# The low half of f2 in a mixture-of-experts stage: made by VectorE behind the first y_lo pieces, not by GpSimd behind the gathers

**Profiler page.** How to read it: one execution, slowest core, us unless ns; L and a number is a source line. 1 busy time by engine, 2 the same in 40 slices (tenths; PEclk the granted TensorE clock), 3 DMA queues, 4 the chain that set the end, 5 groups by cost and what they waited for, 6 DMA issues and landing times. The chain is left out here.

```text
span 1677.5 us, 47696 instructions
## 1 busy us (share of the span) xinstructions
PE 1551.2 (92%) x16246; PEld 1319.2 (79%) x16247; DVE 1310.5 (78%) x2920; ACT 1086.2 (65%) x2284; POOL 948.7 (57%) x1585
## 2 busy tenths in 40 slices
PE   4999999999999999999999999996439999999997
PEld 3788888888888888888888888875337787777776
DVE  7988888888888888888888888773866656666553
ACT  3777777767777777777777777673007654576643
POOL 5856565565655656565565655552115756766663
PEclk9999999999999999999999999998559999999999
DMA  4001010010101101011010110000302433332322
GB/s 163 21 11 40 28 39 28 27 40 28 39 28 30 37 28 39 28 33 35 28 39 28 36 31 27 31 24 30 110 20 71 84 75 84 95 92 66 77 51 26
DMA packets 56726, 77.35 MB, mean 46 GB/s; under 512 B 8160, under 2 KB 50272, under 8 KB 54496
## 3 DMA queue, kind: packets, MB, share of 16 engines
q1 hardware_dynamic: 44256, 57.58, 10.6%
q0 software_dynamic: 12288, 17.05, 6.2%
HBM read 49.17 MB, written 25.43 MB: 44 GB/s over the span
## 5 line engine op out<-in xcount | busy, mean ns | idle before, releaser
L339 POOL TENSOR_TENSOR prob<-prob,p_inv 128x512 f32<-128x512 f32 x128 | 135.4, 1059 | 392.1 <-DVE p_inv L497 392.1
L771 PE MATMUL bank<-w_hi,h_hi 128*128 128x512 f32 x768 | 330.4, 430 | 7.4 <-POOL w_lo L299 3.2
L771 PE MATMUL bank<-w_lo,h_hi 128*128 128x512 f32 x768 | 305.7, 398 | 0.0
L771 PE MATMUL bank<-w_hi,h_lo 128*128 128x512 f32 x768 | 305.2, 397 | 0.0
L351 POOL TENSOR_TENSOR raw<-raw,rstd 128x512 f32<-128x512 f32 x256 | 263.7, 1062 | 5.0
L668 ACT COPY pT<-bank 64x256 f32<-64x256 f32 x512 | 188.0, 367 | 48.2 <-PE bank L827 42.0
L1224 DVE TENSOR_TENSOR y_lo<-y,y_hi 128x512 fp32r<-128x512 f32 x128 | 134.8, 1071 | 74.0 <-ACT y_hi L1316 74.0
L649 ACT ACTIVATE sq<-raw 128x512 f32<-128x512 f32 x256 | 160.8, 628 | 42.1 <-DVE ss L468 25.4
L460 DVE COPY raw<-bank 128x512 f32<-128x512 f32 x256 | 175.1, 685 | 14.9 <-PE bank L771 12.8
L771 PEld LDWEIGHTS bank<-w_hi,h_hi 128*128 128x128 f32 x768 | 145.8, 190 | 39.9 <-issue 4.0
L771 PEld LDWEIGHTS bank<-w_hi,h_lo 128*128 128x128 f32 x768 | 145.4, 189 | 34.9
(11 more groups left out here) (166 smaller groups left out, 3976.1 us busy)
## 6 DMA issues: line engine op xcount, KB each, us to landing
tokx<-row SPq DMA_DIRECT2D x64, 132.0 KB, 1.8
xs<-in_x SPq DMA_DIRECT2D x64, 128.0 KB, 2.1
xr<-in_x SPq DMA_DIRECT2D x64, 128.0 KB, 2.2
out_x<-tok SPq DMA_DIRECT2D x64, 128.0 KB, 2.0
f_raw<-in_fc1T SPq DMA_DIRECT2D x8, 1024.0 KB
f_raw<-in_fc2T SPq DMA_DIRECT2D x8, 1024.0 KB, 4.8
raw<-in_wqkvT SPq DMA_DIRECT2D x4, 512.0 KB, 6.0
v_sb<-in_wqkvT SPq DMA_DIRECT2D x2, 512.0 KB, 7.9
```

The lines of the kernel that those rows point to most:

```text
L339: nc.gpsimd.tensor_tensor(part, part, p_inv[:, half, :].unsqueeze(2).broadcast_to((P, HB, SEQ)), ALU.mult).then_inc(prob_done, 1)
L771: last = nc.tensor.matmul(qkv_bank[b % 3][:], hh[:, r, k, :], ww[:, k, cut], start=n == 0, stop=n == 3 * KD - 1)
```

**Timings so far.**

| what | value |
|---|---|
| time, median of 3 runs | 1681.54 us (1681.41 to 1682.68) |
| profiled execution: time | 1679.32 us |
| profiled execution: span | 1677.5 us |
| PE busy | 1551.2 us (92%) |
| DVE busy | 1310.5 us (78%) |
| ACT busy | 1086.2 us (65%) |
| POOL busy | 948.7 us (57%) |

**Task.**

```python
tok = x.reshape(-1, d)
gate = jax.nn.softmax(tok @ Wgate.T, axis=-1)
vals, idx = jax.lax.top_k(gate.T, bs // E)
idx_flat, w = idx.T.reshape(-1), vals.T
g = _ln(tok[idx_flat], mlp_g, mlp_b).reshape(k_cap, E, d)
y = jnp.einsum('ked,ehd->keh', g, fc1s) + b1s        # fc1: 256 -> 1024
y = jax.nn.gelu(y, approximate=True)
y = jnp.einsum('keh,edh->ked', y, fc2s) + b2s        # fc2: 1024 -> 256
tok = tok.at[idx_flat].add((y * w[..., None]).reshape(-1, d))
```

**Modification.** The subtraction that makes f2's low half moves from GpSimd to VectorE. GpSimd did its four pieces behind the gathers; VectorE does one behind each of the first four y_lo, once ScalarE's high half of that piece is there. Sizes, operands and the semaphore that fc2 waits for stay the same.

```diff
@@ gpsimd @@
-            def split_f2(e):
-                for p in range(PIECES):
-                    cut = slice(p * PW, (p + 1) * PW)
-                    blocks = slice(p * MB // PIECES, (p + 1) * MB // PIECES)
-                    pool.wait_ge(f2_hid, PIECES * e + p + 1)
-                    nc.gpsimd.tensor_tensor(f2_both[:, blocks, 1, :], f2_raw[:, cut].rearrange("p (m d) -> p m d", d=D),
-                                            f2_both[:, blocks, 0, :].bitcast(F32), ALU.subtract).then_inc(f2_lod, 1)
-
             def step(e, r, j, more):
                 if more:
                     gather(e + 1, 1 - r)
-                split_f2(e)
                 if more:
                     split_f1(e + 1)
                 all_added(pool, e)
@@ vector @@
+            def low_f2(e, p):
+                cut = slice(p * PW, (p + 1) * PW)
+                blocks = slice(p * MB // PIECES, (p + 1) * MB // PIECES)
+                dve.wait_ge(f2_hid, PIECES * e + p + 1)
+                nc.vector.tensor_tensor(f2_both[:, blocks, 1, :], f2_raw[:, cut].rearrange("p (m d) -> p m d", d=D),
+                                        f2_both[:, blocks, 0, :].bitcast(F32), ALU.subtract).then_inc(f2_lod, 1)
+
@@ in vector's step, for n in range(NB) @@
                     low_y(e, n)
+                    if n < PIECES:
+                        low_f2(e, n)
                     if more and n == LIST_AT + 1:
                         tokens(e + 1, 1 - r, 0)
                         tokens(e + 1, 1 - r, 1)
```

**Predicted.** TensorE was taken to bound the last stage, stopping before fc2 for GpSimd's low half of f2. 7 x (2.64 + 1.47) = 28.8 us off, less perhaps 1 us, gave 1681.5 - 28 = 1653.5 us, range 1647 to 1663.

**Effect.** New time over old: 0.9828, so faster.

The changed kernel takes 1653.1 us (median, 1651.73 to 1654.5) against 1682.11 us before (1681.41 to 1682.82): ratio 0.9828, 95% interval 0.9811 to 0.9845, 29.0 us less. The profiled execution has a span of 1649.9 us against 1677.5 us, 27.6 us less.

What follows compares the result with a forecast made beforehand.

Steps and rivals of the forecast that it cites:

- What bounds the stage: Last stage: TensorE sets the pace and waits at fc2's first matmul for GpSimd's low half of f2, 18.5 us in all.
- The stop: TensorE at fc2's first matmul, in seven of eight experts: 2.64 us each would come off.
- The slow chunk behind the stop: fc2's first chunk takes 4.24 us against 2.77 us undisturbed; 1.47 us in each of seven experts would come off.
- small new waits: Early in each expert's fc1: perhaps 1 us in all, taken off the gain.
- VectorE's room: VectorE's gaps, 0.97 us before the second y_lo and similar beside it, fit two or three pieces of about 0.69 us.
- The way to a slower kernel: VectorE's pieces delay y_lo and index list; TensorE waits some 5 us per expert: about 1689 us; chance of slower 0.03.
- ScalarE's ring: The ring holds four pieces between ScalarE and VectorE's y_lo; y_lo was to stay less than four behind.
- The other theory: From the experiments: GpSimd's subtractions slow the stage by shutting VectorE out, wherever they stand; no chance given.

**Why the prediction was right, and the term that was mis-sized.**

The prediction was 1653.5 us, and 1653.1 us was measured, against 1682.1 us before. The main cause is the one it named: TensorE, which sets the pace in the expert stage, stopped between fc1 and fc2 in seven of eight experts, because GpSimd made the low half of f2 only behind its eight gathers. The trace of the kernel before has these stops at 19.6 us in all, that of the changed kernel has none, and 6.4 us more come back from fc2 phases of which four had begun at half the clock: 26.0 of the 27.6 us between the two profiled executions.

- *What bounds the stage.* The prediction read it from a wait row, TensorE for GpSimd's f_both, 18.5 us in seven waits. That row named the right releaser. With the same subtractions on GpSimd but ahead of its gathers the kernel took 1655.3 us: what cost time was the place in GpSimd's order, not the engine. (In that place they also hardly held VectorE up: the longest y_lo took 0.98 us.)
- *The stop, 2.64 us each.* A little small: by the starts of the matmuls they were 1.37 us in the first expert and 2.7 to 3.1 us in the other six, 2.79 us on average. With two pieces left behind the gathers the stops sum to 3.5 us and the kernel takes 1656.9 us, with three they sum to 11.0 us and it takes 1665.2 us.
- *The slow chunk behind the stop, 1.47 us in each of seven experts.* This is the step that missed. The prediction read one expert (4.24 us for a chunk of 2.77 us) and multiplied by seven, 10.3 us. Only four of the seven stops were followed by such a chunk, with the granted clock at 0.50 to 0.57 over its first 3 us (1.2 GHz for most of it); behind the other three TensorE ran at 1.00 (2.4 GHz) and lost 0.1 us. The term measures 6.4 us. The sum of both terms was 28.8 us, and the two traces have 19.6 + 6.4 = 26.0 us. That the forecast still came within 0.4 us of the measured median is partly luck. Of the 2.8 us too much the prediction itself gave back 1 us, for small new waits (the rest of the expert stage was 0.5 us longer); parts that the change doesn't touch, ahead of the experts and at the end, happened to differ by 2.1 us the same way between the two profiled executions; and the medians differ by 29.0 us where those executions differ by 27.6. Against other runs of the kernel before, with a median of 1679.9 us, the gain is 26.8 us.
- *VectorE's room.* The prediction let VectorE make the four pieces in its gaps. A piece was put at 0.69 us and measured 685 ns; the fourth was ready 11.6 us before fc2 began, not some 15 us; the index list came 0.6 us later, where 0.7 us was forecast. The way to a slower kernel, VectorE holding back ScalarE's ring, did not occur: the gap before the second y_lo shrank from 0.97 to 0.38 us and stayed a gap.
- *The other theory, GpSimd shutting VectorE out.* The prediction didn't weigh it. GpSimd's subtractions do shut VectorE out: before, a y_lo of 0.69 us took up to 6.06 us, and with the change the longest took 0.70 us, 47.5 us of VectorE's busy time in all. It did not bind TensorE in the kernel before, whose stops ended when GpSimd's pieces did. With four spare subtractions on GpSimd beside the change, which bring back 25 of the 47.5 us, the kernel took 1653.1 us all the same. But it was close: VectorE's result, for which fc2's third chunk waits, then came 0.15 to 0.8 us ahead in seven experts, where the changed kernel has 1.5 to 1.6 us. By an estimate from the trace before, the full shut-out would have cost about 2.9 us in an expert had f2's low half alone come in time. The change took both limits away; a change that removed only the lateness might have gained much less, and no run shows how much.

The Trainium skill, TensorE: Matmul & The Clock Gate, section "HAM oscillation — how this bites in real kernels", says that a DMA wait between two groups of matmuls, if it is long enough, makes the next group start at the lower clock, and that this is paid again at every such wait. The waits here were for GpSimd. This case's trace agrees for four of them: behind them the granted clock was 0.50 to 0.57 over the first 3 us, and the fc2 phase lost 1.4 to 1.6 us. But not every stop of that length was paid for: behind two stops of 3.1 us, as long as those that were paid for, TensorE ran at 1.00 and lost 0.1 us, as it did behind the short first stop of 1.4 us. What told the two from the four (2.7 to 3.1 us) is open.

**To carry over.**

Where an in-order engine feeds two consumers, order its work by who waits first: here GpSimd idled for the index list with f2's high half already there, and doing f2 ahead of the gathers gave within 2.2 us what moving it to another engine gave. Size such a change by the stop on the engine that sets the pace, start to start, and look at every stop for the clock behind it before multiplying one of them. Busy time of an engine with slack is worth nothing until the slack is gone: 25 us put back on VectorE cost nothing, with 0.15 us of margin left at the tightest place. So read the margin of the next limit, too, before calling it harmless.

**What was not expected of the hardware.**

The shut-out lasts for a whole run of GpSimd instructions, not one. Timeline of the kernel before:

```profile
1487.27 6.04 DVE L1224 TENSOR_TENSOR y_lo<-y,y_hi 128x512 fp32r<-128x512 f32 x1 [0.66 <-ACT y_hi L1316]
```

GpSimd ran its four f2 pieces from 1487.77 to 1492.75, and this y_lo, begun half a us earlier beside GpSimd's last gather, was over at 1493.31; the y_lo beside the gather before had taken 0.69 us. The same stretch of the kernel in which GpSimd has three pieces left behind the gathers, back to back (3.76 us), then of the one in which it has two (2.54 us):

```profile
1482.15 4.80 DVE L1224 TENSOR_TENSOR y_lo<-y,y_hi 128x512 fp32r<-128x512 f32 x1 [0.67 <-ACT y_hi L1325]
```

```profile
1474.27 3.58 DVE L1224 TENSOR_TENSOR y_lo<-y,y_hi 128x512 fp32r<-128x512 f32 x1 [0.67 <-ACT y_hi L1325]
```

The held y_lo take 4.80 and 3.58 us: each time GpSimd's run plus 1.0 to 1.1 us. Where each GpSimd subtraction waited for the one before (the four spare ones), or for ScalarE's next piece (f2 ahead of the gathers), the longest y_lo were 2.26 and 0.98 us. The Trainium skill, SBUF — State Buffer, section "SBUF: two separate sides", says that VectorE with two SBUF inputs and GpSimd share a pair of ports under an exclusive lock, held for the whole instruction by whoever starts first. The trace agrees that one blocks the other fully; by the measurement the blocked side waited for all of the back-to-back instructions, and a y_lo that had started before the first of GpSimd's subtractions was held too.

Also new: of the six stops of 1.5 to 1.9 us in the kernel with three pieces behind the gathers none was followed by a lower clock, of the six stops of 2.7 to 3.1 us in the kernel before four were.
